# Rows of queries and keys gathered for two heads at a time instead of one

### What is the reference?

```python
x = x + _L0_conv_ref(_gn(x), ...)            # dynamic 3x3 convolution
x = x + _L1_conv_ref(_gn(x), ...)            # windowed attention, in it:
    qkv = xf @ w_qkv.T + b_qkv               # 3 x 8 heads x 16 channels
    k9, v9 = ...                             # keys, values of 3 x 3 windows
    attn = einsum('bhxyqd,bhxykd->bhxyqk', q * scale, k9)
    attn = softmax(where(vmask, attn, -1e9))
    out = einsum('bhxyqk,bhxykd->bhxyqd', attn, v9)
    out = out.reshape(...) @ w_proj.T + b_proj
```

### What was edited?

The weights' columns are reordered on the host, so that in `split` the channels of two heads alternate from partition to partition. A transfer then takes 32 neighbouring partitions and writes one part of both heads into 16 partitions of `q_rows` or `k_rows`, at two head positions. One semaphore counts the 12 transfers of a pair of heads, where one counted the 6 of a head. The matmuls, and what waits at which slot, stay.

```diff
-ROW_BLOCKS = [(0, 3, 0), (48, 2, 1), (80, 1, 2)]
+PRODUCTS = [(0, 0), (1, 0), (2, 0), (0, 1), (1, 1), (0, 2)]
-LOADS_HEAD = 2 * len(ROW_BLOCKS)
+LOADS_PAIR = 2 * len(PRODUCTS)
...
-                for j in range(HG):
-                    q_from, k_from = slice(D * j, D * j + D), slice(64 + D * j, 64 + D * j + D)
-                    for row, n, k_part in ROW_BLOCKS:
-                        rows = slice(row, row + n * D)
-                        q_src = split[q_from, 0:n, :]
-                        k_src = split[k_from, k_part, :].unsqueeze(1).to_broadcast([D, n, HW])
-                        sp.dma_start(q_rows[rows, g * HG + j, :], q_src).then_inc(s_rows[j], 16)
-                        sp.dma_start(k_rows[rows, g * HG + j, :], k_src).then_inc(s_rows[j], 16)
+                for pair in range(HG // 2):
+                    at = 2 * D * pair
+                    heads = slice(g * HG + 2 * pair, g * HG + 2 * pair + 2)
+                    for r, (q_part, k_part) in enumerate(PRODUCTS):
+                        rows = slice(D * r, D * r + D)
+                        sp.dma_start(q_rows[rows, heads, :], split[at:at + 2 * D, q_part, :]).then_inc(s_rows[pair], 16)
+                        sp.dma_start(k_rows[rows, heads, :], split[64 + at:64 + at + 2 * D, k_part, :]).then_inc(s_rows[pair], 16)
...
-                    pe.wait_ge(s_rows[j], 16 * LOADS_HEAD * (u + 1))
+                    pe.wait_ge(s_rows[j // 2], 16 * LOADS_PAIR * (u + 1))
...
-                    for j in range(HG):
-                        act.wait_ge(s_rows[j], 16 * LOADS_HEAD * unit_of(p, g, a))
+                    for pair in range(HG // 2):
+                        act.wait_ge(s_rows[pair], 16 * LOADS_PAIR * unit_of(p, g, a))
...
+    order = np.arange(3 * C).reshape(3, HEADS // 2, 2, D)
+    order = np.concatenate([order[0:2].transpose(0, 1, 3, 2).reshape(-1), order[2].reshape(-1)])
-        ... "w_qkvT": np.asarray(L1_conv_w_qkv).T, "b_qkv": L1_conv_b_qkv, ...
+        ... "w_qkvT": np.asarray(L1_conv_w_qkv).T[:, order], "b_qkv": np.asarray(L1_conv_b_qkv)[order], ...
```

More of the change, by code:

```diff
@@ L415, in build @@
         s_l = sem("split_l_ready")
-        s_rows = [sem(f"head_rows_loaded{j}") for j in range(HG)]
+        s_rows = [sem(f"head_pair_rows_loaded{j}") for j in range(HG // 2)]
         s_mx = sem("max_scores_ready")
@@ L1223 @@
     group_mean, identity, mask_q, mask_k = constants()
+    order = np.arange(3 * C).reshape(3, HEADS // 2, 2, D)
+    order = np.concatenate([order[0:2].transpose(0, 1, 3, 2).reshape(-1), order[2].reshape(-1)])
     arrays = {
-        "x": x, "w_qkvT": np.asarray(L1_conv_w_qkv).T, "b_qkv": L1_conv_b_qkv, "w_projT": np.asarray(L1_conv_w_proj).T,
+        "x": x, "w_qkvT": np.asarray(L1_conv_w_qkv).T[:, order], "b_qkv": np.asarray(L1_conv_b_qkv)[order], "w_projT": np.asarray(L1_conv_w_proj).T,
         "b_proj": L1_conv_b_proj, "wcT": np.asarray(L0_conv_Wc).T, "bc": L0_conv_bc, "wkk": L0_conv_Wkk, "bkk": L0_conv_bkk,
```

### What does the profiler show before the change?

The page is one execution under the profiler, slowest core; times in us unless marked ns, Lnnn a source line. Parts: engine busy times, 40 slices in busy tenths (PEclk is TensorE's granted clock), DMA queues, the critical chain, the costliest instruction groups (busy, mean ns, idle before and its releaser), DMA issues.

```text
span 4587.3 us, 237592 instructions
## 1 busy us (share of the span) xinstructions
PE 4155.4 (91%) x107416; PEld 2567.0 (56%) x107416; DVE 3785.7 (83%) x8391; ACT 3240.0 (71%) x6689; POOL 1161.5 (25%) x1484
## 2 busy tenths in 40 slices
PE   4899999999999999999999999999899999999988
PEld 1455555555555555555555555555555555555554
DVE  3788888988888888888888888888888888889874
ACT  1477777777777777777777677777677777677776
POOL 1222222222223222223222223222222222232220
PEclk9799999999999999999999999999999999999999
DMA  2244343343342443442443433442433443433431
GB/s 49 54 94 81 68 90 62 77 93 75 75 90 55 84 94 67 79 80 63 89 90 66 83 75 64 94 90 62 88 66 73 94 79 71 90 59 80 94 61 35
DMA packets 161251, 347.52 MB, mean 76 GB/s; under 512 B 44800, under 2 KB 94592, under 8 KB 156144
## 3 DMA queue, kind: packets, MB, share of 16 engines
q1 hardware_dynamic: 160240, 332.32, 36.5%
HBM read 38.85 MB, written 37.75 MB: 17 GB/s over the span
## 4 chain that ended last, share of the span: by engine, by line
PE 52%; DVE 18%; SPq 16%; ACT 5%; DMA 4%; issue 4%; POOL 0%; ACTq 0%; POOLq 0%; DVEq 0%
PE mxp L688 15%; PE misc L688 13%; PE score L688 12%; DVE max_pair L1121 8%; SPq L508 8%; PE acc_a L688 8%; SPq L509 8%; DMA k_rows<-split 4%; PE acc_b L688 4%; ACT probs L959 3%; DVE rest L1086 2%; DVE xn L1039 2%; DVE max_set L1121 1%; DVE max_side L1121 1%; DVE split L1089 1%
## 5 line engine op out<-in xcount | busy, mean ns | idle before, releaser
L959 ACT ACTIVATE probs<-score 128x512 f32<-128x512 f32 (+2 forms) x5120 | 2575.2, 533 | 634.9 <-PE score L688 555.4
L1121 DVE TENSOR_REDUCE max_pair<-mxp 128x1 f32<-128x384 f32 (+1 forms) x3840 | 1987.6, 572 | 355.2 <-PE mxp L688 346.2
L688 PE MATMUL score<-q_rows,k_rows 104*32 104x256 bf16 (+2 forms) x36864 | 1919.3, 271 | 163.6 <-ACT probs L959 115.1
L688 PE MATMUL mxp<-k_rows,q_rows 96*32 96x384 bf16 (+1 forms) x30720 | 1584.3, 286 | 129.6 <-DMA k_rows<-split 83.9
L688 PEld LDWEIGHTS score<-q_rows,k_rows 104*32 104x32 bf16 x36864 | 952.2, 96 | 941.2 <-ACT probs L959 525.7
L688 PEld LDWEIGHTS mxp<-k_rows,q_rows 96*32 96x32 bf16 x30720 | 798.3, 96 | 426.2 <-DVE max_pair L1121 152.1
L688 PE MATMUL acc_a<-probs,v_tok 128*17 128x256 f32 (+4 forms) x15360 | 998.9, 336 | 7.9 <-issue 5.5
L688 PEld LDWEIGHTS acc_a<-probs,v_tok 128*17 128x17 f32 x15360 | 424.2, 97 | 220.6 <-issue 98.5
L631 POOL TENSOR_TENSOR split<-rest,split 128x384 bf16<-128x384 f32 x384 | 358.1, 933 | 729.8 <-DVE split L1089 402.9
L688 PE MATMUL acc_b<-probs,v_tok 128*17 128x256 f32 (+2 forms) x8704 | 514.9, 297 | 3.3 <-issue 2.7
L618 POOL TENSOR_TENSOR rest<-rest,split 128x384 f32<-128x384 f32 x192 | 176.4, 919 | 1214.8 <-ACT rest L930 1214.8
(11 more groups left out here) (78 smaller groups left out, 2958.6 us busy)
## 6 DMA issues: line engine op xcount, KB each, us to landing
q_rows<-split SPq DMA_DIRECT2D x256, 216.0 KB, 4.2
k_rows<-split SPq DMA_DIRECT2D x256, 216.0 KB, 4.8
x_in<-in_x SPq DMA_DIRECT2D x32, 1152.0 KB, 7.7
q_rows<-split SPq DMA_DIRECT2D x256, 144.0 KB, 4.9
k_rows<-split SPq DMA_DIRECT2D x256, 144.0 KB, 4.1
out<-x_old SPq DMA_DIRECT2D x96, 384.0 KB, 2.5
v_tok<-v_tok SPq DMA_DIRECT2D x256, 102.0 KB, 5.0
q_rows<-split SPq DMA_DIRECT2D x256, 72.0 KB, 3.2
```

The costliest lines, as they stand in the source:

```text
L688: last = nc.tensor.matmul(o[part, :], lhsT[:, part], rhs, start=start, stop=stop, skip_group_check=True)
L959: nc.scalar.activation(probs[s % 2][:, j, 0:w], score[n % 2][:, 0:w], ACT.Exp).then_inc(s_ex, 1)
L1121: nc.vector.tensor_reduce(dst, src, AX.X, ALU.max, negate=True).then_inc(s_mr, 1)
```

### How long did it take before?

| what | value |
|---|---|
| time, median of 3 runs (lowest to highest) | 4602.14 us (4587.92 to 4614.15) |
| profiled execution: its own time, its span | 4589.15 us, 4587.3 us |
| TensorE matmul busy | 4155.4 us (91%) |
| VectorE busy | 3785.7 us (83%) |
| ScalarE busy | 3240.0 us (71%) |
| GpSimd busy | 1161.5 us (25%) |
| mean granted TensorE clock | 0.984 |
| chain that ended last: PE, DVE, SyncE's queue, ACT, DMA | 52%, 18%, 16%, 5%, 4% |

### What happened to the run time?

The edit cost 22.5% of the run time.

The kernel after takes 5628.11 us (5624.81 to 5631.13, four runs) against 4595.36 us before (four runs too): ratio 1.2246, 95% interval 1.2218 to 1.2275, slower by 1033 us.

What follows compares the result with a forecast made beforehand. The prediction took TensorE to bound the kernel where the change acts, with a wait for a transfer once in every unit. It summed 363 - 46 - 30 = 287 us of loss, so about 4890 us, range 4720 to 5000.

Steps and rivals of the forecast that it cites:

- what comes later there stops it for as long: At a unit's first row-maximum product TensorE already waits for head 0's last key rows, 62 waits, 83.9 us: no slack.
- 5.85 us later in each of 62 units, 363 us in all: At that product: the twelfth transfer is issued 5.85 us behind the sixth; 62 times this, if all shows, is 363 us.
- The landing behind the twelfth transfer, 4.1 us: Row transfers: time from the issue of the last needed transfer until it lands, claimed the same 4.1 us before and after.
- 76 us are taken back: Savings set against the 363 us: 46 us of ScalarE's wait for all transfers and 30 us of TensorE's wait for exponentials.
- the wait for ScalarE's exponentials: TensorE's wait for ScalarE, 115 us before; said to shrink by 30 us because ScalarE catches up in the stall.
- ScalarE's own wait for all 24 transfers, 46 us: ScalarE's wait for a unit's whole set of row transfers, 46 us in all, said to shrink as its work is held up.
- If reads from 32 partitions made twelve transfers come in as early as six did: Other side: TensorE's wait stays, ScalarE's wait for the set goes, about 4570 us; chance of faster by over 0.5% 0.06.

### Why was the prediction wrong?

The main cause of the measured outcome: each new transfer writes 16 neighbouring partitions, and a train of such transfers is slow. With the same transfers written to every second of 32 partitions, and nothing else changed, the kernel took 4761.62 us instead of 5628.11: 866 of the 1033 us. Copied one to one into 32 neighbours, from the same sources and at the same pace of issue, they gave 4735.49 us in one run. The 166 us by which the kernel with spread writes is still above the kernel before go with the wait for two heads instead of one, which it keeps: its wait for the rows is 197.4 us longer, its matmul busy time 74.5 us, the waits named "issue" are 51.0 us and those for ScalarE's exponentials 36.9 us shorter, together 184.0 against 179.9 us between the two spans. Fast writes with one head at a time were not tried. How much falls to each of the two causes depends on the transfers: with the old ones, the wait for two heads alone cost 403 us, and the new ones another 630; with the spread ones, which are faster than the old, it goes with 166.

Point by point:

- *TensorE stops at the first row-maximum product of a unit, and what comes later there stops it for as long.* Right. That wait grew from 83.9 to 716.4 us.
- *The first product must now wait for 12 transfers instead of 6, 5.85 us later in each of 62 units, 363 us in all.* The mechanism is right and its term well sized for the transfers of before: with the wait for two heads put into the old kernel alone, the wait rose by 373.5 us.
- *The landing behind the twelfth transfer, 4.1 us, is the same as behind the sixth.* This is the step that failed. The number of transfers and the bytes were the same, and from that the prediction took the same speed. The keys' transfers landed in a median of 10.1 us instead, the DMA engines needed 2184 us for bytes that had cost 1674, and the twelfth was in 18.0 us behind the first issue, where 15.1 (10.99 + 4.1) was assumed. The 4.1 us was itself a median over three sizes; the transfer that the product waited for was of the smallest, which landed in 3.2. Of the 632.5 us by which the wait for the rows grew, 373.5 come with the wait for two heads alone, and the new transfers bring the other 259.0.
- *76 us are taken back.* Too much, and two costs on the other side were put at nothing. Of the wait for ScalarE's exponentials, 37.1 us went (30 forecast). ScalarE's own wait for all 24 transfers, 46 us, did go, but no saving shows in TensorE's rows. Against that, matmul busy time grew by 209.3 us: in the 11 us of idling the granted clock drops to its lower level, and the work behind starts there. By the clock records of the two traces, TensorE worked for 603 us at the lower level, where it had been 129; 473 us more at half the clock make 237 us (an estimate). The waits named "issue" grew by 240.7 us.
- *If reads from 32 partitions made twelve transfers come in as early as six did, the time would be 4570 us.* The transfers as changed were slower, not faster. With the writes spread they are indeed faster than before, 1297 against 1674 us of DMA time, and the kernel is still slower than before by 3.6% (3.25 to 3.92): in one phase of each, issuing twelve transfers and the landing of the last took 11.3 us, and with the six of the old kernel 8.3.

So the forecast sum missed in four terms, 758 us together: 269.5 in the wait for the rows, 240.7 in the waits named "issue", 209.3 in matmul busy time, and 38.9 in what was to be taken back.

The Trainium skill, "SBUF — State Buffer", section "Door 1: The DMA port swizzle", says that the speed of a DMA depends on how many of the SBUF's ports its partitions reach: four neighbours share one, 16 neighbours reach four (104 GB/s measured there for 1 MiB), 32 neighbours eight (189 GB/s). The runs agree in kind: 120 to 132 GB/s where each transfer writes 16 neighbours, 235 GB/s where it writes 16 of 32, the ratio a little under two; both rates lie above those that the Trainium skill gives, and the measured ones are those that hold here. By this rule of the Trainium skill the direction could have been read from the diff: the destinations of the largest transfers shrank from 48 neighbours to 16. The runs show that neighbours are slow and spread partitions are not; they do not test the ports as the reason by themselves.

The waits named "issue" follow the slow writes: with the writes spread they are 12.0 us in all. In the trace of the kernel after, 61 of them last over 1.5 us, 301.4 us together, and each of the 61 ends 1.2 to 1.7 us behind the end of a packet of the instruction queue, one of 844 packets that the same 16 DMA engines bring; a moment taken at random lies in that distance in about 7% of cases. So TensorE seems to wait there for instructions that are late behind the row transfers. No run changed this alone, and as a cause it is argued, not shown.

### What carries over to other kernels?

Equal counts and bytes do not make two sets of transfers equal: look at which partitions each one writes, and spread a destination of 16 partitions over 32 if the order of the rows is free, as it is in a sum. Before a wait is widened from one buffer to two, take the time to the last of its transfers, and where that wait already stops the bounding engine, count the lower clock behind the stall as well as the stall.

### What did the runs show of the hardware?

- 16 written partitions are not slow as such. Spread over 32, they land in 3.1 us; as neighbours, in 9.4 to 10.1 us, in a train of transfers with the same sources, sizes and order. Between wider transfers, as in the kernel before, half as many bytes written to 16 neighbours landed in 3.2 us: it is the train that falls behind.
- The pace of issuing did not show the pace of the bytes: the kernel after issues its row transfers 0.64 us apart by the median, while the DMA engines are at 1.0 busy and fall behind. In the kernel before, the third and fourth issue of a head took 1.3 to 1.6 us each in one phase, and its transfers landed in 4 us.
- A wait of 10.6 us on TensorE costs more than itself: the granted clock was 0.50 in the 3.4 us behind it. With the writes spread, behind a wait of 3.9 us, it was 0.65 in the 4.9 us that followed; before the change, behind a wait of 0.9 us, it was still 1.00.
